# Moving the first dense tile into the last recurrent stretch of a recommender kernel

### What is the reference?

```python
sess = concat([emb_item[past_interactions_sess], emb_act[past_actions_sess]], axis=2)   # 1024 x 30 x 256
sess = _bigru_layer(sess, gru_wih0, gru_whh0, gru_bih0, gru_bhh0)
sess = _bigru_layer(sess, gru_wih1, gru_whh1, gru_bih1, gru_bhh1)
pooled_sess = max(sess, axis=1)
...
x = _bn(concat([... 15 features of 128, pooled_sess among them ...], axis=1), bn_g, bn_b)   # 1024 x 1920
h = relu(x @ w1.T + b1)                                                                     # 1024 x 1852
h = concat([cont_features, h, sum_sq, sq_sum, second, sq_cont, neighbor_prices], axis=1)    # 1024 x 1920
h = _bn(h, bn_g, bn_b)
h = relu(h @ w2.T + b2)                                                                     # 1024 x 256
return sigmoid(h @ wout + bout)
```

### What does the change do?

Tile 0 of the first dense layer gets its first ten features inside the recurrence: in cells `ALONE + 3` to `ALONE + 12`, behind the state product, six matmuls each. Banks 0 to 3 then belong to it and to the shared bank, so every cell of the last stretch uses the set of banks 4 to 6. Its table product and the splits of its weights come earlier, the splits and small tables of tile 1 go to cells before the last or right behind it. `dense2(n)` comes one tile of `dense1` later. On VectorE `second_low` comes behind the splits for a later tile, and the queue issues the load of w1 ahead of the load of w2 that waits.

```diff
-W_HI_AT, W_LO_AT = ALONE + FD, ALONE + FD + 1
+W_LO_AT = ALONE + 1
+DENSE_AT = {ALONE + 3 + k: k for k in range(FD - 1)}
+LAST = len(ORDER) - 1
...
-            return (q % 2 if q < HALF else (c if q < ALONE else (q - ALONE + 1) % 2))
+            return (q % 2 if q < HALF else c)
...
+                if q in DENSE_AT:                       # TensorE, behind the state product
+                    k = DENSE_AT[q]
+                    if k == 0:
+                        pe.wait_ge(s_z[0], 2 * T)
+                        pe.wait_ge(s_t2[0], 2 * T)
+                        pe.wait_ge(s_embn, 1)
+                        table_product(0, 16, 2, 2)
+                        pe.wait_ge(s_lo, 1)
+                    pe.wait_ge(s_app, k + 1)
+                    for half in range(2):
+                        feature_products(0, half, k)
+                if q == LAST - 1:
                     pe.wait_ge(s_tab, 5)
                     table_product(1, 16, 2)
+
             for half in range(2):
-                onehot_products(0, half)
-
-            pe.wait_ge(s_sum, 4)
-            dense1(1, 1, 32, 4, between=lambda: dense2(1, start=True))
+                onehot_products(0, half, False)
+            pe.wait_ge(s_lo, 2)
+            pe.wait_ge(s_tab, 7)
+            for k in range(FD - 1):
+                feature_products(1, 0, k)
+            pe.wait_ge(s_tab, 10)
+            onehot_products(1, 0, False)
+            pe.wait_ge(s_app, FD)
+            for half in range(2):
+                feature_products(0, half, FD - 1, True)
+            feature_products(1, 0, FD - 1, True)
+            pe.wait_ge(s_t1, len(ORDER))
+            for k in range(FD - 1):
+                feature_products(1, 1, k)
+                if k == FD // 2:
+                    table_product(0, 32, 4)
+            feature_products(1, 1, FD - 1)
+            onehot_products(1, 1)
+
+            dense1(2, 0, 32, 6, between=lambda: dense2(1, start=True))
             with pe.Fori(0, MT // 2 - 1) as i:
                 for u in range(2):
-                    m = i * 2 + u
-                    dense2(m + 2)
-                    dense1(m + 2, u, (i + (u + 3) // 2 + 1) * 16, m * 2 + 6)
+                    dense2(i * 2 + u + 2)
+                    dense1(i * 2 + u + 3, 1 - u, (i + (u + 4) // 2 + 1) * 16, (i * 2 + u + 3) * 2 + 2)
             dense2(MT - 1)
-
-            dense1(MT - 1, 0, (MT // 2 + 1) * 16, 2 * MT)
             dense2(MT)
             dense2(MT + 1, stop=True)
...
-                if q == W_HI_AT:                        # ScalarE
-                    split_hi(0, 0, 16, None)
+                if q == LAST - 3:
+                    split_hi(1, 1, 16, None)
                 if q == ALONE:
...
                     nc.scalar.activation(prime[:, 15:16], ones[0:1, :], ACT.Sigmoid)
+                    split_hi(0, 0, 16, None)
...
+                if q == LAST - 2:                       # VectorE, behind the cell
+                    tables(0, 0, None, 2)
+                    split_lo(1, 1, None)
+                if q == LAST:
+                    tables(1, 1, None)
...
-            tables(0, 0, None, 2)
             feature_low(FD - 1)
             dve.wait_ge(s_rows, 1)
-            split_lo(1, 1, None)
-            tables(1, 1, None)
...
                     normalise(u, m, h1[:, u, :], bass.ds(m, 1), m * 7 + 7)
-                    second_low(m + 2, u, (i + 1) * 16, h1[:, u, :])
                     split_lo(m + 2, u, m * 2 + 2)
                     tables(m + 2, u, m * 2 + 2)
+                    second_low(m + 2, u, (i + 1) * 16, h1[:, u, :])
```

More of the change, by code:

```diff
@@ L402, in _ @@
                     sp.dma_start(bout[:], d["bout"]).then_inc(s_oth, 16)
-            with sp.Fori(0, MT // 2) as i:
+            sp.wait_ge(s_lo, 1)
+            sp.wait_ge(s_tp, 1)
+            sp.dma_start(w1r[:, 0], d["w1"][2]).then_inc(s_w1[0], 16)
+            with sp.Fori(0, MT // 2 - 1) as i:
                 for u in range(2):
                     m = i * 2 + u
-                    sp.wait_ge(s_lo, m + 1)
+                    sp.wait_ge(s_lo, m + 2)
                     sp.sem_inc(s_tick_sp, 1)
-                    sp.wait_ge(s_tp, m + 1)
-                    sp.dma_start(w1r[:, u], d["w1"][m + 2]).then_inc(s_w1[u], 16)
+                    sp.wait_ge(s_tp, m + 2)
+                    sp.dma_start(w1r[:, 1 - u], d["w1"][m + 3]).then_inc(s_w1[1 - u], 16)
                     sp.wait_ge(s_ylo, m + 3)
                     sp.dma_start(w2r[:, u], d["w2"][:, m + 2]).then_inc(s_w2[u], 16)
+            sp.wait_ge(s_lo, MT - 1)
+            sp.wait_ge(s_tp, MT - 1)
+            sp.dma_start(w1r[:, 1], d["w1"][MT]).then_inc(s_w1[1], 16)
+            for u in range(2):
+                sp.wait_ge(s_ylo, MT + u)
+                sp.dma_start(w2r[:, u], d["w2"][:, MT - 1 + u]).then_inc(s_w2[u], 16)
             sp.wait_ge(s_w2[1], 16 * (MT // 2 + 1))
@@ L593, in row_sums, with table_product @@
                     last.then_inc(s_rows, 1)
+            def table_product(par, w_w1, w_m1e, bank=None):
+                bank = 2 * par if bank is None else bank
+                pe.wait_ge(s_w1[par], w_w1)
+                pe.wait_ge(s_m1e, w_m1e)
+                for t in range(NS):
+                    last = nc.tensor.matmul(ps[32 * t:32 * t + 32, bank, 0:P], emb_n[:, t, :], w1r[:, par, t, :],
+                                            start=True, stop=True, tile_position=(0, 32 * t))
+                last.then_inc(s_tp, 1)
@@ new lines, in feature_products @@
+            def feature_products(par, half, k, last=False):
+                bank, cols = ps[:, 2 * par + half, :], slice(half * CW, (half + 1) * CW)
+                for w, x in ((w_lo, x_hi), (w_hi, x_lo), (w_hi, x_hi)):
+                    mm = nc.tensor.matmul(bank, w[:, par, k, :], x[:, k, cols], start=(k == 0 and w is w_lo),
+                                          stop=(last and x is x_hi and w is w_hi), skip_group_check=True)
+                if last:
+                    mm.then_inc(s_m1, 1)
@@ new lines, in onehot_products, with dense1 @@
+            def onehot_products(par, half, last=True):
+                for part_k in range(3):
+                    mm = nc.tensor.matmul(ps[:, 2 * par + half, :], tab[:, par, part_k, :],
+                                          feat_oh[:, half * CW:(half + 1) * CW], start=False,
+                                            stop=(last and part_k == 2), skip_group_check=True)
+                if last:
+                    mm.then_inc(s_m1, 1)
+            def dense1(m, par, w_w1, w_m1e, between=None):
+                pe.wait_ge(s_lo, m + 1)
+                pe.wait_ge(s_tab, 5 * m + 5)
+                for half in range(2):
+                    for k in range(FD):
+                        feature_products(par, half, k)
+                    onehot_products(par, half)
+                    if half == 0:
+                        if between is not None:
+                            between()
+                        table_product(1 - par, w_w1, w_m1e)
@@ new lines, in dense2 @@
+            def dense2(n, start=False, stop=False):
+                pe.wait_ge(s_ylo, n + 1)
+                for w, x in ((w2_lo, y_hi), (w2_hi, y_lo), (w2_hi, y_hi)):
+                    for m2 in range(2):
+                        for half in range(2):
+                            last = nc.tensor.matmul(ps[:, 4 + 2 * m2 + half, :], w[:, m2 * P:(m2 + 1) * P],
+                                                    x[:, half * CW:(half + 1) * CW], start=(start and w is w2_lo),
+                                                    stop=(stop and w is w2_hi and x is y_hi), skip_group_check=True)
+                last.then_inc(s_m2, 1)
@@ L629, in _ @@
                     transpose_quarter(*second)
[L631 to L690, removed]
+                if q in DENSE_AT:
[7 more added lines that the diff above has]
+                    pe.wait_ge(s_app, k + 1)
+                    for half in range(2):
+                        feature_products(0, half, k)
@@ L824, in _ @@
             normalise_feature(FD - 1)
-            split_hi(1, 1, 16, None)
             act.wait_ge(s_rows, 1)
@@ L1024, in split_lo, with tables, step @@
                 V.tensor_tensor(w_lo[:, par], w1r[:, par, NS:FT], w_hi[:, par], ALU.subtract).then_inc(s_lo, 1)
+            def tables(m, par, w_m1, bank=None):
+                def step(k, ins):
+                    ins.then_inc(s_tab, 1)
+                    dve.wait_ge(s_tab, m * 5 + k)
+                    dve.sem_inc(s_tick_dve, 1)
+                dve.wait_ge(s_tp, m + 1)
+                dve.sem_inc(s_tick_dve, 1)
+                if w_m1 is not None:
+                    dve.wait_ge(s_m1, w_m1)
+                src = ps[:, 2 * par if bank is None else bank, 0:P]
+                step(1, V.tensor_copy(tab[:, par, 0, :], src))
+                step(2, V.tensor_tensor(tab_rest[:, 0, :], src, tab[:, par, 0, :], ALU.subtract))
```

(3 more changed lines are left out.)

### What does the profiler show before the change?

One profiled execution on the slowest core, in us unless ns is written; L12 is line 12 of the kernel. 1 busy time (PEld: TensorE's weight loads), 2 busy tenths in 40 slices (PEclk: granted clock), 3 DMA queues, 4 the chain that ended last, 5 costly groups with the idle time before them and its releaser, 6 DMA issues.

```text
span 1092.1 us, 14044 instructions
## 1 busy us (share of the span) xinstructions
PE 979.3 (90%) x4995; PEld 435.4 (40%) x5010; DVE 651.5 (60%) x1126; ACT 485.8 (44%) x695; POOL 385.1 (35%) x373
## 2 busy tenths in 40 slices
PE   1578777899999999999998999787899999999996
PEld 0122222233333222332222222122477777777774
DVE  5143343466666678788789989688764344343441
ACT  0143343465555555666565665688521121121212
POOL 6777777777777376566104000000000000000000
PEclk9988888899999999999998999899999999999998
DMA  7998899999998599889553332233112112111110
GB/s 102 97 79 104 70 70 70 99 93 109 121 80 144 106 101 168 107 125 122 144 152 99 101 106 69 77 96 90 44 42 75 49 41 82 41 53 69 41 46 1
DMA packets 46020, 95.11 MB, mean 87 GB/s; under 512 B 14542, under 2 KB 18058, under 8 KB 45964
## 3 DMA queue, kind: packets, MB, share of 16 engines
q0 software_dynamic: 11520, 23.62, 34.3%
q1 hardware_dynamic: 34444, 70.77, 20.4%
HBM read 77.83 MB, written 15.86 MB: 86 GB/s over the span
## 4 chain that ended last, share of the span: by engine, by line
PE 82%; DVE 8%; ACT 4%; SPq 2%; DMA 2%; issue 1%; DVEq 0%; ACTq 0%
PE ps L645 20%; PE ps L541 20%; PE ps L570 10%; PE ps L579 9%; PE ps L544 9%; PE ps L675 4%; PE ps L498 2%; DVE r L988 2%; DVE r L991 2%; ACT r L757 2%; PE ps L550 2%; PE ps L651 2%; DMA xs<-layer_h_T 1%; PE ps L555 1%; DVE h L1002 1%
## 5 line engine op out<-in xcount | busy, mean ns | idle before, releaser
L424 POOL DMA_INDIRECT ring<-in_emb_item,ids_ok x312 | 320.2, 1026 | 120.8 <-issue 87.8
L988 DVE SCALAR_TENSOR_TENSOR r<-ps,bhh,r 128x512 f32<-128x512 f32 x120 | 90.0, 750 | 233.0 <-PE ps L579 231.3
L541 PE MATMUL ps<-XH,wx 128*64 128x512 f32 x432 | 125.6, 710 | 32.3 <-ACT XH L727 30.6
L570 PE MATMUL ps<-h,wh 64*64 64x512 f32 x928 | 131.6, 617 | 22.1 <-DVE h L1002 22.0
L747 ACT ACTIVATE r<-ps,brz 128x512 f32<-128x512 f32 x120 | 82.4, 687 | 149.3 <-PE ps L570 149.3
L645 PE MATMUL ps<-x_hi,w_lo 128*128 128x512 f32 x330 | 130.5, 395 | 0.0
L645 PE MATMUL ps<-x_hi,w_hi 128*128 128x512 f32 x330 | 128.6, 390 | 0.0
L645 PE MATMUL ps<-x_lo,w_hi 128*128 128x512 f32 x330 | 128.4, 389 | 0.0
L541 PE MATMUL ps<-xs,wx 128*64 128x512 f32 x480 | 120.2, 623 | 7.3 <-ACT xs L771 5.3
L579 PE MATMUL ps<-h,wh 64*64 64x512 f32 x464 | 120.6, 597 | 0.0
L757 ACT ACTIVATE r<-r,bih 128x512 f32<-128x512 f32 x120 | 86.5, 721 | 41.2 <-DVE r L991 41.1
(11 more groups left out here) (145 smaller groups left out, 1139.4 us busy)
## 6 DMA issues: line engine op xcount, KB each, us to landing
xs<-layer_h_T SPq DMA_DIRECT2D x232, 128.0 KB, 2.8
layer_h_T<-h SPq DMA_DIRECT2D x60, 256.0 KB, 9.7
w1r<-in_w SPq DMA_DIRECT2D x16, 960.0 KB, 4.9
ring<-in_emb_item,ids_ok POOLq DMA_INDIRECT x312, 9.4
act_rows<-small_ids SPq DMA_DIRECT2D x28, 128.0 KB, 9.6
w2r<-in_w SPq DMA_DIRECT2D x17, 128.0 KB, 2.2
E<-in_emb_item,ids_ok POOLq DMA_INDIRECT x32, 6.3
xs<-h SPq DMA_DIRECT2D x4, 128.0 KB, 6.0
```

The source lines that it names most:

```text
L424: pool.indirect_dma_start(dst, None, table, bass.IndirectOffsetOnAxis(ap=idx.bitcast(U32), axis=0)).then_inc(done, 16)
L541: nc.tensor.matmul(ps_rz(q, bank)[rows, :], wx[l][:, f, gate, :], x[f], start=True, stop=False, skip_group_check=True)
L570: last = nc.tensor.matmul(ps_rz(q, bank)[rows, :], wh[l][f * H:(f + 1) * H, 0, gate * H:(gate + 1) * H], old[f * H:(f + 1) * H, :], start= ...
L988: V.scalar_tensor_tensor(r[:, c, :], ps[:, PS_HN, :], bhh[:, l, 2:3], r[:, c, :], ALU.add, ALU.mult)\
```

### What were the times without the change?

| what | us |
|---|---|
| median of 3 runs | 1096.52 (1096.45 to 1097.48) |
| the profiled execution's own time | 1093.9 |
| its span | 1092.1 |
| one cell of the last stretch (state product to state product, 768.52 to 774.44) | 5.9 |
| ScalarE from its square root to the first gate of the second cell alone | 695.0 to 697.8 |
| state product of the third cell alone starts, at half clock | 702.3 |
| first matmuls of dense tile 0, of tile 1 | 776.7, 795.5 |
| `dense2(1)` | 804.4 to 807.4 |
| first matmul of dense tile 2 | 818.3 |
| `dense2` in the loop, one | 2.8 |
| TensorE busy, 840 to 1020, of 180 | 179.1 |

### What happened to the run time?

The edit cost 0.81% of the run time.

| | us |
|---|---|
| changed kernel, median of 4 runs | 1105.93 (1104.79 to 1106.54) |
| kernel before, median of 4 runs | 1097.0 (1096.45 to 1097.68) |
| ratio | 1.0081, 95% interval 1.0065 to 1.0096 |
| the profiled execution's own time, its span | 1106.38, 1104.6 |

The change makes the kernel slower by 8.9 us.

What follows compares the result with a forecast made beforehand. VectorE, no longer TensorE, was taken to set the time behind the last state; later tile 2 (3.4), one dense2 more (2.8) and the end (5.5) gave 11.7 us, plus up to 3 for the clock: 1108.5 us, 1102 to 1115.

Steps and rivals of the forecast that it cites:

- Longer cells: Last stretch of the recurrence: the input product waits for VectorE's addition on shared banks, 0.6 us per cell, 6.6 us in 11.
- Start of the lone cells: First cells alone: the weight split delays the second, the third's input product joins the chain at half clock, together about 4.4 us.
- the small tables and the split two cells before the last: Late cells of the recurrence: small tables and the split at LAST - 2 add 1.4 us.
- VectorE as the bound behind the last state: Behind the recurrence: VectorE's tables take 29 us after the last state, so dense tile 2 starts 3.4 us later.
- The idle time of TensorE ahead of tile 2: Between the last state and dense tile 2: TensorE idle for some 8 us.
- the loop of tiles: Dense tile 2 to the end of the last tile: one more second-layer product, 2.8 us.
- The end: Behind the last tile: three second-layer products instead of two, each waiting for single split buffers, about 15 us, 5.5 us more.
- The sum: Whole kernel: 3.4 + 2.8 + 5.5 = 11.7 us slower, and up to 3 us if the clock falls in idle time.

### Why was the prediction right, and where it was off?

**The cause.** Two losses made the kernel 8.9 us slower: a later second layer (0.63% when run alone) and the moved dense tile (0.36%), beside 0.81% for the whole change and 1.01% when it was run again. The larger comes about as the second dense layer, put one tile later, still reads its high and low parts from single buffers: a split can only begin when the product before is done, and TensorE or a relu waits behind it. This order alone, in the kernel before, took 1103.13 us where the kernel before took 1094.99, and the changed kernel with the second layer put back in its old order took 1098.82. With a second set of these buffers, and nothing else changed, the kernel took 1096.87 us, where the changed kernel took 1105.83 us on the same chip and the kernel before 1095.49. These 9.0 us are more than the later order costs (about 7 us), as a second set also takes away a wait of 4.0 us that the kernel before has at its end; that kernel with two sets was not run.

The smaller loss is the moved dense tile, 3.8 us (1098.82 against 1094.99 us). The stretch of 15 cells that hides its 60 matmuls became 9.7 us longer. Of the 13.8 us of matmuls that left the stretch behind the last state only 5.3 came back there, with the second layer in its old order, because VectorE, and no longer TensorE, set the time: in the changed kernel it had the tables for dense tile 2 ready 28.5 us behind the last state of the recurrence.

**Longer cells: right.** The forecast said that cells sharing one set of banks have the input product behind the addition that reads the old one, and grow by 0.6 us. They grew from 5.87 to 6.40 us, 5.9 us in 11 cells where 6.6 were said. The kernel before with the shared set alone also had cells of 6.40 us and took 7.0 us more (1102.0 us, beside 1094.99), with TensorE idle in the gap, so the six dense matmuls are not what stretches them.

**Start of the lone cells: right in kind, too large in size.** For the weight split and an input product at half clock in the first cells without another chunk beside them, 4.4 us were said; 2.2 were measured at the fourth cell's state product (712.10, 709.87 before). The input product that came onto the chain took 4.5 us (701.17 to 705.70), not twice its 2.8 us, since full clock returned within it; the state product behind it then took 1.9 us, where the kernel before ran its own at half clock (3.7 us). So the last state came 9.5 us later, not 12.4. The extra 1.4 us said for the small tables and the split two cells before the last was met: 7.76 us from one state to the next there, 6.40 in the others.

**VectorE as the bound behind the last state: right.** 29 us were said from the last state to the tables of dense tile 2; it was 28.5, on a chain of VectorE with steps of ScalarE in it. The idle time of TensorE ahead of tile 2, said as 8 us, came in three pieces of 4.0, 2.9 and 1.4 us. Tile 2 started 0.2 us later than before instead of 3.4, nearly all by what the cells had been given too much.

**The step that failed: the loop of tiles.** Between the start of tile 2 and the end of the last tile the forecast counted only one more product of the second layer, 2.8 us. It became 5.5 us. Not foreseen was a wait of 2.4 us in tile 2: the table product there waits for a relu on ScalarE, and that stands in ScalarE's queue behind the split that waits for the first product of the second layer. With two sets of buffers this wait was gone. This error and that in the start of tile 2 run against each other (2.7 us too little, 3.2 too much), so the closeness of the sum is in part luck.

**The end: right in the difference, with the clock left open.** Three products of the second layer behind the last tile instead of two, each waiting for the single buffers, were said to take 5.5 us more; from the end of the last tile to the end of the last product it was 5.1 us more. The two levels were both read too low. The forecast had 9.6 us for the kernel before, but its trace has 12.2 (1070.93 to 1083.16), as its last product of the second layer ran at half clock; after the change it was 17.4 and not 15, with half clock in the last product again, so this cancels. The last product of all then took 5.29 us instead of 3.59. That part was left to the clock in the forecast, and it is doubtful that the change causes it: the same product took 5.3 us in every variant profiled, also in the kernel before with one shared set of banks, where nothing else changed at the end. The 3.59 us stand only in the one profile of the kernel before.

**The sum.** 11.7 us and up to 3 for the clock were forecast from the trace. The spans differ by 12.5 us and the medians by 8.9, because the traced run of the kernel before was one of its fastest; 1.7 us of the 12.5 are that last product.

### What carries over to other kernels?

When work moves off the engine that sets the time, ask what held the place it moves to: here two sets of PSUM banks let the next input product run early. Giving one away cost 7.5 us in the cells by itself, 9.7 us with the splits and tables that moved along, and the moved work gave back 5.3 us. When a consumer moves one stage later in a pipeline, count the buffers of its inputs again: with single buffers the hand-over became a wait where no dense tile lay between two products to hide it, at the end above all, and in the middle of the loop it cost nothing. And look at the queue of the engine behind a wait: a split that waits holds up the relu that stands behind it.

### What did the runs show of the hardware?

After 4.0 us without work (787.3 to 791.3) TensorE came back at half clock: the granted clock of 790 to 800 was 0.66 after the change and 1.00 before, and matmuls that start 0.23 us apart at 2.4 GHz started 0.43 us apart at 1.2 GHz until about 797. These first matmuls of the changed kernel show it (timeline of TensorE):

```profile
791.30 0.77 PE L620 MATMUL ps<-x_hi,w_lo 128*128 128x512 f32 x1 [3.99 <-DVE tab_rest L1067]
791.86 0.63 PE L620 MATMUL ps<-x_lo,w_hi 128*128 128x512 f32 x1
792.29 0.63 PE L620 MATMUL ps<-x_hi,w_hi 128*128 128x512 f32 x1
```

The Trainium skill, "TensorE: Matmul & The Clock Gate", Part 1, puts it as "the default state is throttled, and activity releases the throttle"; the trace agrees. Here it cost little, since VectorE set the time until tile 2 started. At the end of the kernel it does count: the last product of the second layer took 5.5 us behind a wait of 3.3 us, and 3.0 us behind a wait of 1.3 us in the changed kernel with two sets of split buffers.
